# Turned query rows through the query scores' ring of PSUM banks, copied by ScalarE

## What was changed

The tr jobs leave ring V. Ring A becomes, step by step, two ddq jobs of step g and two tr jobs of step g-1. ScalarE, in place of VectorE, copies the turned rows to `work`, with the EPS_K tile as the bias of an Identity activation; it does so after the two query exponentials of the step, and the key exponentials of the step, which stood one part behind each query exponential, now stand behind the copies. TensorE waits for the context of a pair at its first at job.

```diff
--- before.py
+++ after.py
@@ -107,9 +107,16 @@
     return [block for block in ffn_sequence() if block[0] != "g"]
 
 
+def query_ring():
+
+    scored = [[("ddq", g, j) for j in range(2)] for g in range(STEPS)]
+    turned = [[("tr", g, j) for j in range(2)] for g in range(STEPS)]
+    return scored[0] + [job for g in range(1, STEPS) for job in scored[g] + turned[g - 1]] + turned[-1]
+
+
 LATER_A = (
     QK_ORDER
-    + [("ddq", g, j) for g in range(STEPS) for j in range(2)]
+    + query_ring()
     + [("o", h, k) for h in range(H) for k in range(KT)]
     + ffn_ring_a()
 )
@@ -150,7 +157,7 @@
             yield from ddk_jobs(*ddk_ahead(g))
             if g == 0:
                 yield "turned", 3
-        elif what != "ddq":
+        elif what in ("ctx", "at"):
             yield from ((what, g, j) for j in range(2))
 
 
@@ -653,6 +660,11 @@
                         if s == 0:
                             written_a(("q", pair, H - 1))
                         scores(qS, pair, s, [bank("a", ("ddq", g, j)) for j in range(2)], a_full)
+                    elif what == "tr":
+                        for j in range(2):
+                            written_a(("ddq", g, j))
+                            turn(bank("a", ("tr", g, j)), [work[:, j, M * n + m * P:M * n + (m + 1) * P]
+                                                           for m in range(MT) for n in range(2)], a_full)
                     else:
                         for j in range(2):
                             ps = bank("v", (what, g, j))
@@ -669,12 +681,10 @@
                                     last = nc.tensor.matmul(context, eps_k[:].to_broadcast([P, P]), vsum[:, g, :],
                                                             start=False, stop=True)
                                 last.then_inc(v_full, 1)
-                            elif what == "tr":
-                                written_a(("ddq", g, j))
-                                turn(ps, [work[:, j, M * n + m * P:M * n + (m + 1) * P]
-                                          for m in range(MT) for n in range(2)], v_full)
                             else:
-                                written_v(("tr", g, j))
+                                if s == 0:
+                                    written_v(("ctx", pair, j))
+                                written_a(("tr", g, j))
                                 for n in range(2):
                                     for m in range(MT):
                                         last = nc.tensor.matmul(ps[:, n * (DH + 1):(n + 1) * (DH + 1)],
@@ -955,21 +965,36 @@
                     last.then_inc(hi_ready, 1)
                     if n >= 10:
                         exp_k(0, (2 * NT * (n - 10) + 5) // 6, (2 * NT * (n - 9) + 5) // 6)
+                def take_turned(g):
+
+                    for j in range(2):
+                        i = MIX_A[("tr", g, j)]
+                        act.wait_ge(a_full, a0 + (i + 1))
+                        if g:
+                            act.wait_ge(v_full, v0 + (MIX_V[("at", g - 1, j)] + 1))
+                        nc.scalar.activation(work[:, 2 + j, :], psA[:, i % BANKS, :], ACT.Identity,
+                                             bias=eps_k[:]).then_inc(a_empty, 1)
+
+                act.wait_ge(vsum_added, 1)
                 for g in range(STEPS):
                     pair, s = divmod(g, NT // 2)
                     for j in range(2):
                         i = MIX_A[("ddq", g, j)]
                         act.wait_ge(qbias_ready, L * 2 * STEPS + (2 * g + j + 1))
                         if g:
-                            act.wait_ge(v_full, v0 + (MIX_V[("tr", g - 1, j)] + 1))
+                            act.wait_ge(a_full, a0 + (MIX_A[("tr", g - 1, j)] + 1))
                         for n in range(2):
                             last = nc.scalar.activation(work[:, j, M * n:M * (n + 1)],
                                                         psA[:, i % BANKS, M * n:M * (n + 1)], ACT.Exp, scale=DN,
                                                         bias=qbias[:, g % 4, j, n:n + 1])
                         last.then_inc(a_empty, 1)
+                    if g:
+                        take_turned(g - 1)
+                    for j in range(2):
                         part_ = 2 * ((s + 2) % 4) + j
                         if part_ < 6 and NT // 2 <= g + 2 <= STEPS + 1 and g + 2 < 4 * (NH // 2):
                             exp_k((g + 2) // 4, (2 * NT * part_ + 5) // 6, (2 * NT * (part_ + 1) + 5) // 6)
+                take_turned(STEPS - 1)
                 for h in range(H):
                     for k in range(KT):
                         i = MIX_A[("o", h, k)]
@@ -1449,6 +1474,8 @@
                         if g == 0:
                             take_turned(3)
                         continue
+                    if what == "tr":
+                        continue
                     if what == "ctx" and L == 0 and g < 3:
                         (blocks, keys, bounds)[g]()
                     for j in range(2):
@@ -1465,11 +1492,6 @@
                             nc.vector.scalar_tensor_tensor(out=qbias[:, g % 4, j, :], in0=qmax[:, g % 2, j, :], scalar=-DN,
                                                            in1=ndiag[:, 0, 2 * s:2 * s + 2, 2 * pair + j], op0=ALU.mult,
                                                            op1=ALU.add).then_inc(qbias_ready, 1)
-                        elif what == "tr":
-                            ps = job("tr", g, j)
-                            if g:
-                                dve.wait_ge(v_full, v0 + (MIX_V[("at", g - 1, j)] + 1))
-                            nc.vector.tensor_scalar(work[:, 2 + j, :], ps, EPS_K, None, ALU.add).then_inc(v_empty, 1)
                         else:
                             ps = job("at", g, j)[:, 0:2 * (DH + 1)].rearrange("p (t d) -> p t d", t=2)
                             nc.vector.reciprocal(rden[:, g % 2, j, :], ps[:, :, DH * j]).then_inc(rden_done, 1)
```

## The computation

```python
def _softmax_kernel(x, proj, is_query):
    dh = x.shape[-1]
    data_norm = dh ** (-0.25)
    ratio = proj.shape[0] ** (-0.5)
    dd = jnp.einsum('bhnd,md->bhnm', x * data_norm, proj)
    diag = 0.5 * jnp.sum(x * x, axis=-1) * data_norm ** 2
    if is_query:
        stab = jnp.max(dd, axis=-1, keepdims=True)
    else:
        stab = jnp.max(dd, axis=(-1, -2), keepdims=True)
    return ratio * (jnp.exp(dd - diag[..., None] - stab) + EPS_K)

def _linear_attention(qp, kp, v):
    k_sum = kp.sum(axis=2)
    d_inv = 1.0 / jnp.einsum('bhnm,bhm->bhn', qp, k_sum)
    ctx = jnp.einsum('bhnm,bhnd->bhmd', kp, v)
    return jnp.einsum('bhnm,bhmd,bhn->bhnd', qp, ctx, d_inv)
```

## The kernel as it stood

| what | value |
| --- | --- |
| time, median of three runs | 1220.77 us |
| span of the profiled execution | 1218.3 us |
| TensorE busy | 1112.5 us, 91% of the span |
| VectorE busy | 782.8 us, 64% |
| ScalarE busy | 345.8 us, 28% |
| GpSimd busy | 164.3 us, 13% |
| chain that ended last | PE 75%, DVE 17%, ACT 3% |
| attention, stretch 120 to 226 us | PE busy 96.0 us, DVE 81.7, ACT 43.0; granted clock 0.95 |
| attention, stretch 580 to 692 us | PE busy 102.5 us, DVE 77.5, ACT 42.8; granted clock 0.98 |

### Profiler output for the unedited kernel

The page is one execution under the profiler, slowest core; times in us unless marked ns, Lnnn a source line. Parts: engine busy times, 40 slices in busy tenths (PEclk is TensorE's granted clock), DMA queues, the critical chain, the costliest instruction groups (busy, mean ns, idle before and its releaser), DMA issues.

```text
span 1218.3 us, 15560 instructions
## 1 busy us (share of the span) xinstructions
PE 1112.5 (91%) x5696; PEld 901.0 (74%) x5696; DVE 782.8 (64%) x1639; ACT 345.8 (28%) x614; POOL 164.3 (13%) x130
## 2 busy tenths in 40 slices
PE   3989898999999996988889999999999998997895
PEld 3766898987777775766889977777778886886431
DVE  6587777679674657577777678765644147129656
ACT  4346334325221210237334225121210110001212
POOL 4230202000000003200202000000004125002116
PEclk8999989999999998999999999999999999999797
DMA  6210101003221022000101004111525111010001
GB/s 207 116 67 1 36 1 31 6 5 101 73 61 53 9 78 74 0 1 0 36 1 36 1 5 138 54 44 52 212 69 203 36 36 34 1 34 0 1 5 65
DMA packets 34796, 60.39 MB, mean 50 GB/s; under 512 B 19456, under 2 KB 20416, under 8 KB 34080
## 3 DMA queue, kind: packets, MB, share of 16 engines
q1 hardware_dynamic: 12352, 40.23, 10.2%
q10 hardware_dynamic: 22368, 19.11, 4.9%
HBM read 48.85 MB, written 10.49 MB: 49 GB/s over the span
## 4 chain that ended last, share of the span: by engine, by line
PE 75%; DVE 17%; ACT 3%; issue 2%; POOL 2%; DMA 0%; POOLq 0%; ACTq 0%; DVEq 0%
PE ps_a L491 9%; PE ps_a L493 8%; PE ps_a L492 8%; PE ps_v L491 8%; PE ps_v L493 8%; PE ps_v L492 8%; PE ps_v L667 5%; PE ps_a L750 5%; PE ps_v L680 3%; PE ps_v L853 3%; DVE qmax L1462 2%; PE ps_a L610 2%; PE ps_v L512 2%; DVE ht_lo L1263 2%; PE ps_a L512 2%
## 5 line engine op out<-in xcount | busy, mean ns | idle before, releaser
L491 PE MATMUL ps_a<-ht_hi,w_hi 128*128 128x512 f32 x496 | 196.4, 396 | 1.7 <-DVE headmask_r L1334 0.9
L493 PE MATMUL ps_a<-ht_hi,w_lo 128*128 128x512 f32 x496 | 193.7, 391 | 0.0
L492 PE MATMUL ps_a<-ht_lo,w_hi 128*128 128x512 f32 x496 | 193.6, 390 | 0.0
L878 ACT ACTIVATE work<-ps_a,col_sb 128x512 f32<-128x512 f32 x96 | 66.6, 718 | 216.7 <-PE ps_a L493 147.4
L491 PE MATMUL ps_v<-w_hi,ht_hi 128*128 128x512 f32 x224 | 91.0, 406 | 23.6 <-POOL w_lo L1102 10.3
L491 PEld LDWEIGHTS ps_a<-ht_hi,w_hi 128*128 128x128 f32 x496 | 93.6, 189 | 24.9 <-DVE headmask_r L1334 1.3
L1492 DVE TENSOR_TENSOR xm<-ps_v,xm 128x512 f32<-128x512 f32 x80 | 55.3, 691 | 87.7 <-PE ps_v L493 87.1
L493 PEld LDWEIGHTS ps_a<-ht_hi,w_lo 128*128 128x128 f32 x496 | 93.4, 188 | 20.0
L492 PEld LDWEIGHTS ps_a<-ht_lo,w_hi 128*128 128x128 f32 x496 | 93.6, 189 | 19.4
L1261 DVE CAST ht_hi<-work 128x512 fp32r<-128x512 f32 x64 | 41.0, 641 | 100.5 <-PE ps_a L493 97.0
L491 PE MATMUL ps_v<-w_hi,f_hi 128*128 128x512 f32 x256 | 101.6, 397 | 0.0
(11 more groups left out here) (206 smaller groups left out, 2145.1 us busy)
## 6 DMA issues: line engine op xcount, KB each, us to landing
stage<-wstream SPq DMA_DIRECT2D x62, 512.0 KB, 3.6
adj_d<-adj_win ACTq DMA_DIRECT2D x16, 256.0 KB, 2.8
adj<-adj_d ACTq DMA_DIRECT2D x2, 2048.0 KB, 12.6
xt_d<-xt_hi SPq DMA_DIRECT2D x2, 1024.0 KB, 5.0
xt_d<-xt_lo SPq DMA_DIRECT2D x1, 2048.0 KB, 11.4
ht_hi<-xt_d ACTq DMA_DIRECT2D x1, 2048.0 KB, 8.1
ht_lo<-xt_d ACTq DMA_DIRECT2D x1, 2048.0 KB, 12.8
x_again<-x ACTq DMA_DIRECT2D x8, 256.0 KB, 9.4
```

Source lines behind the costliest of these rows:

```text
L491: nc.tensor.matmul(ps, left[0], right[0], start=first, stop=False)
L492: nc.tensor.matmul(ps, left[0], right[1], start=False, stop=False)
L493: return nc.tensor.matmul(ps, left[1], right[0], start=False, stop=last)
L878: nc.scalar.activation(work[:, n % 4, :], psA[:, i % BANKS, :], func, **how).then_inc(a_empty, 1)
```

## Measured

Faster: a run takes 1.1% less time than it did.

The changed kernel takes 1207.53 us (median of four runs, 1204.8 to 1209.51) against 1220.45 us of the kernel before beside it (1216.4 to 1227.12): a ratio of 0.989, 95% interval 0.986 to 0.992. Timed once more with the experiments it took 1206.79 us against 1219.24 us, 0.990 (0.987 to 0.992). So it is 1.1% faster, about 13 us, where about 4 us were forecast.

What follows compares the result with a forecast made beforehand. Attention was taken as bound by TensorE, with VectorE close behind. Terms of -13, +9 and +2 us gave -2 to -3 us, with one more off: 1217 us, range 1209 to 1225 (8 times in 10).

Steps and rivals of the forecast that it cites:

- the last pair: Attention's last pair, with no key scores to hide behind: perhaps 1 us a layer added, 2 us in the sum.
- The costs: Attention, ring A tighter: query scores wait for the previous step's exponentials; 9 us at transitions between pairs plus 2 us.
- the stall at the change of pairs: Three transitions between pairs in each of two layers: scores wait an estimated 1.45 us each, 9 us added.
- the size of the gain: Attention: nearly all of 13.7 us of TensorE's turning waits should go, counted as 13 us off, before added costs.
- I count 13 us off: Attention: turning waits for ring V banks holding key scores, 6.3 and 7.4 us in the layers, nearly all gone.
- one more for the rest: Attention: one more us off because VectorE, with less work a step, ends its other waits sooner.
- 1.4 us less a step: VectorE in attention: two copies of 692 ns leave each step, so its other waits end sooner; one us off allowed.

## Looking back

### Why the prediction was wrong

**Main cause of the gain.** In the kernel before, steps with key scores ran at the pace of VectorE's queue: TensorE could turn query rows only into a bank that still held key scores, and VectorE copied those behind the residual add and two maxima. Four such steps in each of two layers took 7.7 to 9.1 us; in the changed kernel they take 5.5 us, which is TensorE's own work. That is 21 us off in the traces. With the ring changed alone 17 of the 21 us went: four of the eight steps took 5.5 us and four 6.5. The tighter ring gives 11 us of it back where pairs change and in the last pair, smaller savings at the start and the end add 5 us, and 15.3 us are left in the profiled pair, 12.5 to 13 us in the timed runs.

**The costs were right.** The forecast had 9 us for the stall at the change of pairs (query scores wait for the exponentials of the step before, behind the key exponentials) and 2 us for the last pair. The traces show 8.1 and 2.6. That ScalarE's key exponentials make most of this stall is shown by moving them one step later: it fell from 1.35 to 0.34 us in two of three places, and the time from 1207 to 1200.6 us.

**The step that failed is the size of the gain.** It was taken from the recorded idle of one kind of wait, TensorE's turning of query rows behind key-score copies, 13.7 us: "I count 13 us off", with one more for the rest. The removed loss is 26 us (21 in the steps with key scores, 5 at the start and the end). A second kind of wait stood beside the one that was counted, in the kernel before, first layer (L589 the scores, L1472 VectorE's copy of turned rows):

```profile
PE ps_v L589 <- DVE work L1472: 1.1, 2, 0.6
```

Three things were missing:

- One kind of wait was counted, and recorded idle understates a stall of TensorE. Seven of the nine waits counted were 1.39 us each, 9.7 us, and lay in the eight steps with key scores, which lost 21.0 us. Another 2.3 us of idle was on record in these steps, over both layers, and was left out: key scores that waited for VectorE's copies of turned rows (the line above), a wait that the change takes away too. The other 9 us are recorded nowhere. One step shows where they are: it lost 2.26 us, of which 1.63 from first key score to turning (recorded: 1.39), 0.36 between turning and output, 0.18 between query and key scores (recorded: 0.05) and 0.09 behind the output. In a steady stream a block's recorded end lies 0.16 us behind the next block's start (turning to 179.85, output from 179.69 before the change), so a gap shows only beyond that. The Trainium skill, Perfetto Trace Analysis, section Tensor Engine Instruction (MATMUL, LD_WEIGHTS), says that TensorE's end time is estimated and not observed; the trace agrees as far as this overlap goes.
- One of those eight steps, with 2.3 of these 9 us, had no recorded wait at all: TensorE ran at half clock in it and filled the time in which it waits in its like. It was no shorter for that; its like in the other layer, at full clock, waited 1.39 us and lost 2.2.
- The clock was left out. Attention had 10.2 and 3.5 us of half clock (1.2 of 2.4 GHz) before, none in the changed kernel's first profile and 3.4 us in its second. They begin behind the stalls: at 132.8 us after TensorE had idled 2.1 us, at 156.7 us after it had idled 0.56 and 1.39 us. Over many executions the mean granted clock rises from 0.9655 to 0.9706. Within either kernel's own executions 0.001 of clock goes with 0.7 us, so this part is about 3.6 us of the 13, an estimate; that is a correlation, not an experiment. It is a part of the lengths above and does not come on top of them.

The step lengths were in reach: a step with key scores took 7.7 us where TensorE's work in it is 5.5 us. The Trainium skill, Perfetto Trace Analysis, section Optimization Strategy, reads a gap that repeats on the engine that should be busy as a possible sign of too little SBUF or PSUM for the next tile. The trace agrees: 1.39 us came back seven times, and moving two of a step's eight jobs to the other ring of PSUM banks ended it.

**Which part did it.** None alone gives it all, and that was not foreseen. With only the ring changed the kernel took 1213.0 us (6.6 us off). With the ring changed and ScalarE's exponentials in the new order, VectorE still copying, it took 1212.4. With ring and ScalarE, but the key exponentials between the query exponentials, 1217.2, almost all of the gain lost. With the new order alone, 1218.4. With the copy on ScalarE alone, 1233.7, that is 14.4 us slower. Only all three give 1206.8. The forecast put no price on the new order; it is worth 10 us once ring and engine are changed.

**Not VectorE's load.** The forecast counted "1.4 us less a step" as a help. Two idle reductions of 0.68 us a step, put back into the changed kernel, cost nothing that the timing shows (1206.9 us), though in its trace three of the eight steps with key scores are 0.8 us longer, where the attention output waits for VectorE's key copies. In the kernel before, dropping an add of 0.68 us from half of the steps gained 9.5 us, since every step with key scores waited for that queue. The work counts only while TensorE waits for the end of the queue.

Open: what the clock would cost by itself, since no run held it fixed; and what GpSimd does in the 7.2 us before its reduction of the key maximum, which the profile does not show. That reduction comes late enough to put whatever stands behind it on VectorE into the path: with the residual adds moved there, TensorE waited 2.0 and 1.5 us for the context copies, against 0.5 and 0.8 without.

### What to carry to other kernels

Measure a stage by the time from one iteration to the next against its shortest iteration, and not by summing the recorded idle before matmuls: here, in the eight steps with key scores, the idle said 12 us (9.7 for the one wait that was counted) and the iterations 21. When a ring of banks is made tighter, look at what its new releaser has queued ahead of the release, and move that work in the same edit; moving the same copy to another engine made the kernel 14 us slower to 6 us faster, depending on the ring and on the order of that engine's list. Work that nobody waits for is free only on an engine whose queue nobody waits for either.

### What the runs showed of the hardware

A small VectorE instruction can take almost eight times as long while GpSimd works on SBUF. In the changed kernel the bias (128x2, usually 0.16 us) took 1.24 us when a GpSimd subtraction of 128x1024 had begun 1.2 us before it; the next one took 0.16 us again:

```profile
200.09 2.38 POOL L1127 TENSOR_TENSOR w_lo<-stage,w_hi 128x1024 fp32r<-128x1024 f32 x1
...
201.25 1.24 DVE L1492 SCALAR_TENSOR_TENSOR qbias<-qmax,ndiag 128x2 f32<-128x2 f32 x1
...
203.12 0.16 DVE L1492 SCALAR_TENSOR_TENSOR qbias<-qmax,ndiag 128x2 f32<-128x2 f32 x1
```

It ends when the GpSimd instruction ends (202.47). The same trace has three more biases that start during such a subtraction: they take 0.78 to 1.73 us and end with it. In the kernel before there are two, 1.57 and 1.35 us, both in step 1, where the two longest of the nine waits stood (2.1 and 1.9 us). The Trainium skill, SBUF — State Buffer, section SBUF: two separate sides, states that a VectorE instruction with two SBUF inputs and a GpSimd instruction that reads SBUF lock each other out for a whole instruction. These rows agree: the bias reads two tiles from SBUF, the subtraction reads two as well, and the bias waited for its end.

Half clock did not always cost half: in the kernel before, a stretch of 6.8 us at half clock lay over steps 4 and 5, which then took 9.1 and 7.8 us against 8.3 and 7.7 us in the other layer without it, 0.9 us in all. The 1.65 us of it in step 4 came behind TensorE's wait and cost 0.8 us, the full half. The 5.1 us in step 5 cost 0.1 us: at full clock TensorE waits 1.39 us for VectorE there, and at half clock it worked through that time.
